# The expert stage run as sixteen half experts, the second half of the tokens brought in while the first is computed

## The edit

The expert stage is cut into 16 slots, each one expert for one group, in the order `SLOTS`: five experts of group 0, then group 1's mixed in. Two chunks of a slot are a unit of 1,024 columns, and there are 32 units. TensorE, ScalarE and the PSUM banks work by chunks of 512 columns, VectorE's splits by units of 1,024. The output product runs four chunks behind the hidden product.

Layer 0, the norms and the routing, and the style's application to the tokens, are done for each group by itself. TensorE has both groups of layer 0 before the experts, but group 1's statistics, norms, style, routing and gates are placed between the units 1 to 12. There are six buffers of split expert weights (two before), because an expert's weights are used by two slots. The weights are split between the units.

ScalarE writes the high part in every unit but 7, 15, 23 and 31, where VectorE casts it. The inverse square roots of the norms 1, 2 and 4, and that of norm 3 for group 1, are one `pow` instruction on GpSimd each; before they were some nine small VectorE instructions. The adding into `x2T` is a DMA with accumulation, issued by GpSimd, in 13 of the 16 slots; VectorE does it in two, and in the last the gated output goes into the following products directly. The adapter's matrices are picked by domain before they are multiplied by `up` (8 products instead of 18). The layers 2 and 3 of group 0 run within the last units. The hardware loops are gone; everything is unrolled.

```diff
-NBUF = 4
-NHID = 2
-NPAIR = 2
-LAG = 2
-LAST = NE - 1
-CL = NG * FC
-LAG_L = 4
-HIGH = (1, 3)
-HIGH_L = (1, 3, 4, 6)
+SLOTS = ((0, 0), (0, 1), (0, 2), (0, 3), (0, 4), (1, 0), (1, 1), (0, 5),
+         (1, 2), (0, 6), (1, 3), (0, 7), (1, 4), (1, 5), (1, 6), (1, 7))
+NS = len(SLOTS)
+NCH = FC * NS
+NU = NCH // 2
+AT = {ge: i for i, ge in enumerate(SLOTS)}
+NW = 6
+NHID = 3
+NBUF = 4
+NRING = 4
+LAG = 4
+DIRECT = (AT[0, NE - 1], AT[1, NE - 2], AT[1, NE - 1])
...
+def high(u):
+    return u % 8 != 7
...
+        gates = [gates01[:, half[0]], gates01[:, half[1]], flat(cg, 0), flat(cg, 1)]
+        gated = [flat(z, 0), flat(x1, 0), flat(z, 1), flat(x1, 1)]
+        x2T = [h2[:, g, :] for g in range(NG)]
...
+            def inverse_root(n, g):
                 count[0] += 1
-                ins.then_inc(p_chain, 1)
-                between()
-                pool.wait_ge(p_chain, count[0])
-            pool.wait_ge(z_ready[1], 1)
-            pool.wait_ge(domain_ready, 1)
-            pool.wait_ge(adapt_out, NPACK)
-            for b in range(NB):
-                entry = pool.value_load(domain[0:1, b:b + 1], min_val=0, max_val=ND + 1)
-                V.tensor_copy(adapt_b[:, b, :], expert_of(adapt, entry)).then_inc(adapt_sel, 1)
+                pool.wait_ge(var_ready, count[0])
+                V.tensor_tensor(n.inv[:, gs[g]], n.v[:, gs[g]], expo[:], ALU.pow).then_inc(inv_ready, 1)
+            def add_out(s):
+                g, e = SLOTS[s]
+                pool.wait_ge(out_gated, s + 1)
+                if e == 0:
+                    pool.wait_ge(x2T_init, g + 1)
+                else:
+                    pool.wait_ge(out_added[g], 16 * e)
+                pool.dma_start(x2T[g], gated[s % NRING], accum_op=ALU.add).then_inc(out_added[g], 16)
...
+            inverse_root(n1, 0)
+            inverse_root(n2, 0)
+            inverse_root(n1, 1)
+            inverse_root(n2, 1)
+            add_out(0)
+            inverse_root(n3, 1)
+            for s in range(1, 4):
+                add_out(s)
+            pick_adapters()
+            for s in range(4, 13):
+                if s not in DIRECT:
+                    add_out(s)
+            inverse_root(n4, 0)
+            add_out(13)
+            inverse_root(n4, 1)
...
+            def weights_high(e):
+                for part, (raw, hi) in enumerate(((w1raw, w1h), (w2raw, w2h))):
+                    act.wait_ge((ld_first if e < 2 else ld_rest)[part], 16)
+                    if e >= NW:
+                        act.wait_ge(hid_used, FC * AT[1, e - NW] + FC)
+                    A_(hi[e % NW][:], raw[:, e, :], ACT.Copy).then_inc(w_hi, 1)
...
+            def relu(n):
+                u = n // 2
+                e = SLOTS[n // FC][1]
+                src, b = bank[HID_BANKS[n % 4]][:], bias_w[:, e, n % FC:n % FC + 1]
+                act.wait_ge(hid_mm, n + 1)
+                if u >= NHID:
+                    act.wait_ge(hid_lo, u - NHID + 1)
+                ins = A_(chunk(hid, n), src, ACT.Relu, bias=b)
+                if high(u):
+                    if u >= NBUF:
+                        act.wait_ge(hid_used, 2 * (u - NBUF) + 2)
+                    ins = A_(chunk(hidh, n), src, ACT.Relu, bias=b)
+                ins.then_inc(hid_f, 1)
...
+            gelus(0)
+            weights_high(0)
+            gelus(1)
+            weights_high(1)
...
+            first_sum(0)
+            styled(0, range(2, G), hs_part)
+            weights_high(2)
+            for u in range(NU):
+                relu(2 * u)
+                if u == 0:
+                    gate_exp(0)
+                relu(2 * u + 1)
+                if u == 1:
+                    weights_high(3)
+                if u == 3:
+                    weights_high(4)
+                if u == 4:
+                    normed(1)
+                if u == 5:
+                    first_sum(1)
+                if u == 7:
+                    styled(1, range(G, NB), hs_ready[1])
+                if u == 8:
+                    weights_high(5)
+                if u == 9:
+                    gate_exp(1)
+                if u == 12:
+                    act.wait_ge(ang_set, 1)
+                    A_(trig[:], ang[:], ACT.Sin).then_inc(trig_done, 1)
+                if u == 14:
+                    weights_high(6)
+                if u == 16:
+                    weights_high(7)
+                    adapter_rows(0)
+                if u == 18:
+                    adapter_rows(1)
+                if u == 20:
+                    bring_in(ACT.Gelu)
+                if u == 28:
+                    adapter_gelu(0)
+            adapter_gelu(1)
...
+            def split_hidden(u):
+                dve.wait_ge(hid_f, 2 * u + 2)
+                if u >= NBUF:
+                    dve.wait_ge(hid_used, 2 * (u - NBUF) + 2)
+                if not high(u):
+                    casts[0] += 1
+                    V.tensor_copy(hidh[u % NBUF][:], hid[u % NHID]).then_inc(hid_hi, 1)
+                    dve.wait_ge(hid_hi, casts[0])
+                V.tensor_tensor(hidl[u % NBUF][:], hid[u % NHID], hidh[u % NBUF][:].bitcast(F32),
+                                ALU.subtract).then_inc(hid_lo, 1)
...
+            for u in range(NU):
+                split_hidden(u)
+                if u == 0:
+                    weights_low(1, (1,))
+                    combine(0)
+                if u == 1:
+                    weights_low(2)
+                    root = first_stats(1)
+                    first_rows(1, root)
+                if u == 2:
+                    root = second_stats(1, root)
+                if u == 3:
+                    weights_low(3)
+                    dve.wait_ge(inv_ready, root)
+                    V.scalar_tensor_tensor(nmr[:, gs[1]], n2.mv[:, gs[1], 0], -1.0, n2.inv[:, gs[1]],
+                                           ALU.mult, ALU.mult).then_inc(nmr_ready, 1)
+                if u == 4:
+                    gate_out(0)
+                    weights_low(4)
+                if u == 5:
+                    turned_stats(1)
+                    root = variance(n3, 1, TOK_EPS, lng2[:])
+                    gate_out(1)
+                if u == 6:
+                    for i in range(3):
+                        link(shift(i, 1))
+                    dve.wait_ge(inv_ready, root)
+                    style_factors(1)
+                if u == 7:
+                    gate_out(2)
+                    dve.wait_ge(hs_ready[1], 1)
+                    split_styled(1)
+                if u == 8:
+                    best_logits(1)
+                if u == 9:
+                    gate_out(3)
+                    combine(1)
+                if u == 10:
+                    weights_low(5)
+                    domains()
+                    reduced_angles()
+                    V.memset(gT[A:A + 1, :], 1.0).then_inc(gT_one, 1)
+                if u == 14:
+                    rotation_rows()
+                if u == 15:
+                    weights_low(6)
+                if u == 17:
+                    weights_low(7)
+                if u == 29:
+                    root = last_stats(0)
+                if u >= 11 and u % 2 == 1:
+                    s = (u - 3) // 2
+                    gate_out(s)
+                    if s in DIRECT:
+                        add_direct(s)
+                if u == 30:
+                    dve.wait_ge(rot_done, 16)
+                    last_rows(0, root)
+            gate_out(NS - 1)
+            root = last_stats(1)
+            last_rows(1, root)
...
+            def hidden(n):
+                s, c = n // FC, n % FC
+                g, e = SLOTS[s]
+                w, cs, o = e % NW, slice(c * P, (c + 1) * P), bank[HID_BANKS[n % 4]][:]
+                if n >= 4:
+                    pe.wait_ge(hid_f, n - 3)
                 if c == 0:
-                    route(1)
-                if c == LAG:
-                    pe.wait_ge(w_lo0, 2)
-                    pe.wait_ge(x2T_init, 2)
-                if c >= LAG:
-                    pe.wait_ge(hid_lo, c - LAG + 1)
-                    output(c - LAG, 0)
-            turn_gates(0)
-            turn_gates(1)
-            def expert(e, par):
-                for c in range(FC):
-                    if c == 0:
-                        pe.wait_ge(w_lo, 2 * e - 1)
-                    pe.wait_ge(hid_f, FC * e + (c - NPAIR + 1))
-                    hidden(c, par)
-                    pe.wait_ge(hid_lo, FC * e + (c - LAG + 1))
-                    if c == LAG:
-                        pe.wait_ge(w_lo, 2 * e)
-                        pe.wait_ge(combT_ready, NG)
-                        pe.wait_ge(out_gated, e)
-                    output((c - LAG) % FC, par if c >= LAG else 1 - par)
-            with pe.Fori(1, LAST - 1, 2) as e:
-                expert(e, 1)
-                expert(e + 1, 0)
-            pe.wait_ge(w_lo, 2 * LAST - 1)
-            for k in range(CL):
-                pe.wait_ge(hid_f, FC * LAST + (k // 2 - 1 if k < 4 else k - 3))
```

(251 more changed lines are left out.)

822 lines of the change are left out of this document (300 added, 522 removed).

## The program it belongs to

```python
# layer 0: one of three GELU branches for each sample, residual, LayerNorm
out = where(c == 0, nr(x), where(c == 1, tsr(x), where(c == 2, sr(x), 0)))
x1 = layernorm(x + out) * gamma + beta
# layer 1: LayerNorm, normalization over the tokens, style from the subject, then 8 experts, 2 per token
h = layernorm(x1) * ln_g + ln_b
h = (h - h.mean(tokens)) * rsqrt(h.var(tokens) + 1e-8) * softplus(g) + b      # g, b from a small MLP
gates, idx = top_k(softmax(h @ router_w), 2);  gates /= gates.sum()
hid  = relu(einsum('nd,edf->nef', h, exp_w1) + exp_b1)                        # 8 experts, 512 wide
eout = einsum('nef,efd->ned', hid, exp_w2) + exp_b2
x2 = x1 + einsum('ned,ne->nd', eout, combine)
# layer 2: down projection, GELU, the adapter of the domain, up projection, residual, LayerNorm
# layer 3: a rotation of neighbouring features by theta and phi
```

## Where the time went without the edit

| | |
|---|---|
| time, median of 3 | 161.06 us (160.99 to 161.33) |
| the profiled execution, its own time | 161.08 us |
| span in the trace | 159.3 us |
| TensorE busy | 144.1 us, 90% |
| VectorE busy | 128.6 us, 81% |
| ScalarE busy | 86.5 us, 54% |
| GpSimd busy | 2.5 us, 2% |
| mean granted TensorE clock | 0.939 |
| chain that ended last | TensorE 75%, VectorE 19%, DMA 3% |

### One profiled run, no edit

How to read it: one execution, slowest core, us unless ns; L and a number is a source line. 1 busy time by engine, 2 the same in 40 slices (tenths; PEclk the granted TensorE clock), 3 DMA queues, 4 the chain that set the end, 5 groups by cost and what they waited for, 6 DMA issues and landing times.

```text
span 159.3 us, 2203 instructions
## 1 busy us (share of the span) xinstructions
PE 144.1 (90%) x674; PEld 112.5 (71%) x674; DVE 128.6 (81%) x378; ACT 86.5 (54%) x113; POOL 2.5 (2%) x12
## 2 busy tenths in 40 slices
PE   7999899799969999999999999999999999999500
PEld 7444698688948778888888888888888888555400
DVE  3049487999999997699698796996996998928994
ACT  3195389614232666855857677577559576810100
POOL 0000000000400000000000000000000000000000
PEclk9999999857995699999999999999999999999975
DMA  4799800000000730830040030030300300000011
GB/s 136 276 409 440 350 6 0 0 0 0 4 0 5 238 157 18 256 135 1 0 132 0 0 132 0 10 121 0 107 25 0 132 0 0 0 6 0 0 66 66
DMA packets 3816, 12.85 MB, mean 81 GB/s; under 512 B 824, under 2 KB 1232, under 8 KB 3424
## 3 DMA queue, kind: packets, MB, share of 16 engines
q1 hardware_dynamic: 3088, 12.20, 20.5%
q10 hardware_dynamic: 720, 0.55, 1.2%
HBM read 12.18 MB, written 0.57 MB: 80 GB/s over the span
## 4 chain that ended last, share of the span: by engine, by line
PE 75%; DVE 19%; DMA 3%; issue 1%; ACT 0%; DVEq 0%
PE pair L1077 9%; PE pair L1080 9%; PE pair L1078 9%; PE pair L1088 8%; PE pair L1090 8%; PE pair L1089 8%; PE pair L969 5%; DVE n_st L683 3%; PE pair L990 3%; DVE branch L940 3%; DMA wl<-w_l 3%; PE pair L977 2%; DVE n_mv L689 2%; PE pair L1056 2%; PE pair L988 1%; DVE x L823 1%
## 5 line engine op out<-in xcount | busy, mean ns | idle before, releaser
L501 ACT ACTIVATE w2m<-pair,bias 128x1024 f32<-128x1024 f32 x28 | 31.3, 1117 | 25.5 <-PE pair L1080 24.7
L736 DVE TENSOR_TENSOR hidl<-w2m,hidh 128x1024 fp32r<-128x1024 f32 x28 | 34.2, 1223 | 7.8 <-ACT hidh L505 7.3
L1077 PE MATMUL pair<-hsh,w1h 128*128 128x512 f32 x56 | 23.4, 419 | 0.0
L1080 PE MATMUL pair<-hsl,w1h 128*128 128x512 f32 x56 | 23.1, 413 | 0.0
L1078 PE MATMUL pair<-hsh,w1l 128*128 128x512 f32 x56 | 22.8, 407 | 0.0
L1088 PE MATMUL pair<-hidh,w2h 128*128 128x512 f32 x56 | 22.1, 395 | 0.0
L1089 PE MATMUL pair<-hidh,w2l 128*128 128x512 f32 x56 | 22.0, 392 | 0.0
L1090 PE MATMUL pair<-hidl,w2h 128*128 128x512 f32 x56 | 22.0, 392 | 0.0
L505 ACT ACTIVATE hidh<-pair,bias 128x1024 fp32r<-128x1024 f32 x14 | 15.5, 1106 | 0.0
L1080 PEld LDWEIGHTS pair<-hsl,w1h 128*128 128x128 f32 x56 | 11.1, 198 | 3.1 <-DVE hsl L697 0.4
L1078 PEld LDWEIGHTS pair<-hsh,w1l 128*128 128x128 f32 x56 | 11.1, 198 | 2.5
(11 more groups left out here) (177 smaller groups left out, 223.4 us busy)
## 6 DMA issues: line engine op xcount, KB each, us to landing
w1raw<-w SPq DMA_DIRECT2D x1, 2048.0 KB, 11.8
w2raw<-w SPq DMA_DIRECT2D x1, 2048.0 KB, 16.2
rot<-rot_all SPq DMA_DIRECT2D x1, 1536.0 KB, 6.2
hs<-gates_all SPq DMA_DIRECT2D x3, 512.0 KB, 3.4
gates<-gates_all SPq DMA_DIRECT2D x3, 512.0 KB, 3.7
wsm<-w_small SPq DMA_DIRECT2D x1, 730.0 KB, 7.2
xf<-x_feat SPq DMA_DIRECT2D x2, 256.0 KB, 4.2
hs<-gates_all SPq DMA_DIRECT2D x2, 256.0 KB, 3.3
```

Of the source, the lines that this page charges most:

```text
L501: ins = A_(hid[c % NHID], src, ACT.Relu, bias=b)
L736: V.tensor_tensor(hidl[c % NBUF][:], hid[c % NHID], hidh[c % NBUF][:].bitcast(F32), ALU.subtract).then_inc(hid_lo, 1)
L1077: M(o, w1h[par][:, cs], flat(hsh, h), start=True, stop=False)
L1080: ins = M(o, w1h[par][:, cs], flat(hsl, h), start=False, stop=True)
```

## Expected

VectorE was to bound the first eleven units, TensorE the other 21: start 30, stage 101, ScalarE and low clock 3, end 12.5, a span of 146.5 us; with 1.8 us beside it 148.3 us, range 143 to 155.

## Timing with the edit

Change in run time: +2.8%.

The changed kernel takes 165.5 us (median of 4 runs, 164.94 to 166.25), the kernel before 161.03 us (160.89 to 161.33): 1.028 times as long, with an interval of 1.022 to 1.033. The forecast was 148.3 us, faster. Ratios here leave out executions that lie well above the fastest of their kernel, so a ratio can differ a little from that of the medians.

What follows compares the result with a forecast made beforehand.

Steps and rivals of the forecast that it cites:

- The start: Ahead of the expert stage: the first expert product comes near 30 us instead of 46.35, 16 us earlier.
- The half of the front work for one group: Between layer 0 and the experts: half the mostly VectorE work, 10.4 us, plus some 4 us of latencies that don't halve.
- The first eleven units: Start of the expert stage: VectorE sets the pace with 40 us, where TensorE needs 30 and about 4 us.
- The step that failed: Expert stage after unit eleven: 21 units at 2.72 us of TensorE, plus 4 us of other products.
- some 3 us for ScalarE and a low clock: Added to the stage: ScalarE close behind TensorE may add 1 or 2 us; a low clock at the start costs 2 us.
- the tail: After the last expert product: 12 to 13 us follow instead of 19, as group 0's last layers are inside the stage.
- the 19 that the forecast set beside it: After the last expert product, kernel before: 19 us, set against 12 to 13 us for the changed kernel.
- The way to slower that the prediction named: First eleven units: VectorE's turns leave TensorE waiting, half clock, 60 us instead of 40, 168 us in all; slower had chance 0.05.
- 146.5 forecast: Whole span: 30 + 101 + 3 + 12.5 = 146.5 us, with 1.8 us beside the span.
- 104 forecast: Expert stage: 101 us for its units and other products, plus 3 us for ScalarE and a low clock.

## Review

### Why the prediction was wrong

The main cause of the measured 165.5 us: VectorE works in order, and in the expert stage TensorE has only two units (of 12 products each) of slack before it needs the next low part. The change put VectorE work that the next low part does not need between these splits, so that TensorE waited 11.7 us for VectorE inside the stage, where before it waited for none. Of these, 7.2 us are after the eleventh unit, where the forecast had none. After two of the waits it ran at half clock, at some 1.7 us each time. Moving group 0's last layers (5.5 us of VectorE instructions) to where VectorE was idle, and spreading 3.2 us of small ones, with the rest of the change left in, gave 157.46 us: 0.975 of the kernel before, where the change as made is at 1.028. The first of these moves alone gave 159.11 us (0.974), the second alone 161.87 us (1.002). That the two add up is not shown.

**The start was right to 2.5 us.** The first expert product was put at 30 us and came at 32.5, 13.7 us earlier than before. The half of the front work for one group costs more than half, in part since its small dependent instructions don't get shorter: a step of an inverse square root took 0.16 us for eight samples and takes 0.16 us for four.

**The first eleven units were right.** In the first eleven units 40 us were given to VectorE's share, with splits (the subtractions that make the low parts), front work of group 1, weights and routing in one sum. Its eleventh split ended at 72.9, 40.5 us after the first product. TensorE was paced by VectorE there, as forecast: VectorE was busy for 36.8 of the 42 us from 32 to 74.

**The step that failed is the rest of the stage.** It was counted as 21 units at 2.72 us of TensorE plus 4 us of other products, 61 us, and some 3 us for ScalarE and a low clock. From the end of the eleventh split to the end of the last product it took 78.1 us, 14 us more. VectorE's average load was light enough there (27 of 40 us from 84 to 124), and from the average the forecast took it out of the sum. But a block in an in-order program costs by its place, not by the average:

- After unit 10: 2.2 us of wait (as the distance of two starts less 0.23 us) and 1.6 us for eight products at half clock. The low part of unit 11 stood behind domains, angles and a memset.
- At the end: 1.9 us and 3.6 us of wait, then the last products and transposes at half clock, some 1.7 us. Of the 3.6 us, 2.1 us of wait for the last addition remained when the block was moved. The forecast had booked group 0's last layers as work that leaves the tail, which was right for the tail (12.1 us, forecast 12.5; but the kernel before had 14.6 us there, and not the 19 that the forecast set beside it). It had not asked what they do to the units 29 to 31, which they lie between.
- The products that aren't expert products took 8.0 us after the eleventh split, where 4 had been put, 0.8 of them at half clock. The expert products are 0.2315 us apart and not 0.227, a mean that eight shorter transposes among the 326 products had lowered; the 249 that were left took 57.6 us, 0.5 more than the 21 units were given. One wait of 0.8 us is for ScalarE's copy of the adapter's rows, and each new start of TensorE costs some 0.1 us.
- The forecast's 3 us for ScalarE and a low clock go against these. What is listed then makes up the 14 us to within 1 us.

**The way to slower that the prediction named was the wrong one.** It had the clock at half through the first eleven units, for 168 us. The time came near that by chance, but the granted clock was 1.00 from 32 to 74, although TensorE was idle for 5.1 of those 42 us, in waits of at most 1.4 us.

**ScalarE was no limit.** It was given 1 to 2 us in the forecast. With 8 of its passes taken away (4.6 us of its work, with 2.8 us of casts given to VectorE in exchange) the kernel took 166.08 us, no less than with them. The stage grew by 1.5 us, all of it in two waits for VectorE.

**What still separates the repaired kernel from the forecast.** With both moves the span is 154.9 us, against 146.5 forecast. It starts its experts at 31.7 (1.7 us), needs 111.1 us for the stage (104 forecast), and 12.1 us after it. In that stage TensorE still waits 6.1 us for low parts, 4.5 of them in the first eleven units, which the forecast had allowed for. A wait of 1.6 us behind the rotation rows of unit 14 and one of 2.1 us for the last addition are left, and 9.3 us of other products. None of these was taken away by a run, so their worth is read from the trace alone.

### What to carry to other kernels

Where one engine feeds another through a short ring, place what else the feeder has to do by the slack at that point, instruction by instruction: compare the longest run of foreign instructions between two hand-overs with what the consumer has in store, not the two engines' loads. When work is pulled forward out of a tail, look at what it now stands ahead of; it may have an idle stretch a few microseconds later, as here, where 5.5 us of it fitted nearly free into 5.2 us of idleness. And before an engine is called the limit because others wait for it, take some of its work away: ScalarE was what VectorE waited for, by 25.7 us, and 4.6 us less of it, in exchange for 2.8 us more of VectorE, made nothing faster.

### What the runs showed of the hardware

- In the changed kernel waits of up to 1.4 us, 5.1 us in all from 32 to 74, left the granted clock at 1.00. A wait of 2.05 us, after one of 0.5 us some 5.5 us earlier, was followed by eight products up to 0.43 us apart, which is the 1.2 GHz level, before it was 2.4 GHz again; the same wait and slow products stand in the trace with the late layers alone. The length of one wait does not settle it: a wait of 2.07 us near the end of the stage was followed by half clock in the trace with the late layers alone (at 142.18) and not in the trace with both moves (at 139.42). The Trainium skill ("TensorE: Matmul & The Clock Gate", Part 1) says that "the default state is throttled, and activity releases the throttle", and that the number of slow products differs from run to run for one kernel. The half clock after long waits agrees with the first. For the second, the runs here show the mean clock of one kernel, that with the late layers alone, between 0.960 and 0.989, with its time between 161.07 and 157.37 us.
- A `pow` of 128x4 on GpSimd took 1.0 us, and one at 48.67 took 1.9 us. Most finished while VectorE did other rows; one, ahead of the stage, held VectorE for 0.4 us. In place of the nine small VectorE instructions of each root, which had some 7 us in all, VectorE has 1.4 us, for the one root that it kept. What that is worth in the time of the kernel no run shows.
- The accumulating DMA of 256 KB landed 3.3 to 4.5 us after its issue (medians of the two kinds). TensorE waited for none of them by the trace.
